# A graph layer and a mixture-of-experts FFN on one core: a re-timed schedule, another order of the table stores, single tiles last

## What was changed

- The model's durations for TensorE steps, gathers and record loads are replaced.
- The short last tile is normalised second instead of last; the table is 25 whole tiles in size, and every store to it writes whole tiles. The short tile of x is loaded in two parts, 48 rows and 5.
- The second raw batch is normalised inside the scheduled part, by ACT alone (12 rows; the first batch still has 8 on ACT and 4 on DVE).
- The counts that tell where the records of the second and third dense unit begin move into the scheduled part, beside the sixth build group.
- The path flag is set after the first third of the first batch's statistics.
- Weight loads and the second block of records wait until the whole table is stored; the linear layer's weights have a semaphore of their own.
- The gathered pair of tiles 17 and 18 becomes two units of one tile.

```diff
-GATHERED = [Unit("G", 0, 0, 1, P)] + [Unit("G", i, 2 * i - 1, 2, PAIR) for i in range(1, 10)]
+GATHERED = [Unit("G", 0, 0, 1, P)] + [Unit("G", i, 2 * i - 1, 2, PAIR) for i in range(1, 9)]
+GATHERED += [Unit("G", 9, 17, 1, P), Unit("G", 10, 18, 1, P)]
...
-    now, clock, gather = 34.0, 3.4, {}
+    now, clock, gather = 32.0, 33.5, {}
...
-        clock += 1.25 * len(quad(b, i))
-        gather[b] = clock + 3.0 if b >= RAW_BATCHES else 37.0 + 5.0 * b
+        if b >= RAW_BATCHES:
+            clock += 1.3 * len(quad(b, i))
+        gather[b] = clock + 2.8 if b >= RAW_BATCHES else (38.0, 51.0)[b]
...
+    put("dve", 39.0, "rowstats", 1)
+    put("act", 44.0, "rows", 1)
+    put("dve", 44.6, "rowshifts", 1)
...
-            return 1.45 if name == "batch" else 0.95
+            return 1.65 if name == "batch" else 1.13
...
-        return {"mult": 0.86 * half, "merge": 0.5 * len(batches_of(u)), "lin": 1.72 * half,
-                "turn": 0.44 * half, "l1a": 2.2 * half, "l1b": 1.75 * half, "l1c": 1.75 * half,
-                "l2": 1.9 * half, "tgt": 0.25, "spr": 0.86 * half, "l3": 3.2 * half}[name]
+        return {"mult": 0.86 * half, "merge": 0.48 * len(batches_of(u)), "lin": 1.86 * half,
+                "turn": 0.65 * half, "l1a": 2.75 * half, "l1b": 1.9 * half, "l1c": 1.9 * half,
+                "l2": 2.1 * half, "tgt": 0.35, "spr": 1.0 * half, "l3": 3.8 * half}[name]
...
+            if of == COUNT_AT:
+                for w in range(1, len(DENSE)):
+                    put("dve", begin - 3.9, "count", w)
+                    put("pe", now, "counted", w)
+                    put("dve", now + 0.1, "begin", w)
...
-        groups = [(4 * g, 4) for g in range(6)] + [(N_TILES - 1, 1)]
+        groups = [(0, 4), (N_TILES - 1, 1)] + [(4 * g, 4) for g in range(1, 6)]
...
-        ACT_TILES = (3, 3, 3, 3, 3, 3, 1)
-        ACT_ROWS = 8
+        ACT_TILES = (3, 1, 3, 3, 3, 3, 3)
+        ACT_ROWS = (8, 12)
...
             load_records(0)
+            sp.wait_ge(s_table, 16 * len(groups))
+            load_linear()
+            load_records(1)
             load_weights()
...
-                if n == 4:
-                    act.dma_start(table[t0 * P:(t0 + n) * P, :].rearrange("(t p) d -> p t d", p=P),
-                                  xn_all[:, t0:t0 + n, :]).then_inc(s_table, 16)
-                else:
-                    act.dma_start(table[t0 * P:N_NODES, :], xn_all[0:TAIL, t0, :]).then_inc(s_table, 16)
+                act.dma_start(table[t0 * P:(t0 + n) * P, :].rearrange("(t p) d -> p t d", p=P),
+                              xn_all[:, t0:t0 + n, :]).then_inc(s_table, 16)
...
+                    if b == 0 and i == 0:
+                        choose_path()
...
-            row_statistics(0)
-            choose_path()
             row_shifts(0)
-            for b in range(1, RAW_BATCHES):
-                row_statistics(b)
-                row_shifts(b)
-            for v in range(1, len(DENSE)):
-                count_smaller(v)
-            for v in range(1, len(DENSE)):
-                begin_windows(v)
```

More of the change, by code:

```diff
@@ L20 @@
 N_CHUNKS = -(-N_EDGES // P)
+WHOLE = TAIL // 16 * 16
 TAIL_EDGES = N_EDGES - (N_CHUNKS - 1) * P
@@ L91, in users_of @@
     return [u for u in GATHERED if b in batches_of(u)]
+COUNT_AT = 5
 GROUPS = [(v, g) for v in range(len(DENSE)) for g in range(-(-WINDOWS[v] // GROUP))]
@@ L166, in piece_ready @@
             v, g = GROUPS[k]
-            t = 24.0 + 0.75 * (REC0[v] + g // 4 * BLOCK + BLOCK)
+            loaded = REC0[v] + g // 4 * BLOCK + BLOCK
+            t = 30.0 + 0.8 * max(0, loaded - BLOCK) + (6.0 if loaded > 2 * BLOCK else 0.0) + 2.0
             t = max(t, after(("build", k - 1), 1.6)) if k else t
@@ L263 @@
 ORDER, UNITS = schedule()
+STAGES = [item[0] for item in ORDER["pe"]]
+COUNTED_BEHIND = STAGES[:STAGES.index("counted")].count("batch")
 class WorkingSet:
@@ L271, in build @@
           ew1, b1, sw2, ew2, b2, sw3, ew3, b3, gate_w, gate_b, out, force_general=False):
-    table = nc.dram_tensor("normalised_rows", [N_NODES, D], F32)
+    table = nc.dram_tensor("normalised_rows", [N_TILES * P, D], F32)
     assert len(UNITS) == len(GATHERED) + len(DENSE)
@@ L318, in build @@
         thresholds = sb("thresholds", [P, THRESH])
+        smaller = sb("smaller", [P, THRESH, LOOK])
         smaller_n = sb("smaller_n", [P, len(DENSE), THRESH])
@@ L340, in build @@
         falling = dense_flat[:, COLS + N_CHECK:COLS + 2 * N_CHECK]
-        smaller = dense_flat[:, 2 * COLS:2 * COLS + THRESH * LOOK].rearrange("p (n i) -> p n i", i=LOOK)
         ident = sb("ident", [P, P])
@@ L426, in build @@
         s_w = sem("s_w")
+        s_linear = sem("s_linear")
         s_pad = sem("s_pad")
@@ L496, in build @@
         s_gen_add = sem("s_gen_add")
-        ACT_TILES = (3, 3, 3, 3, 3, 3, 1)
-        ACT_ROWS = 8
-        N_LOADS = 13
+        ACT_TILES = (3, 1, 3, 3, 3, 3, 3)
+        ACT_ROWS = (8, 12)
+        N_LOADS = 11
         block = ctx.enter_context(nc.Block())
@@ L532, in _ @@
                     sp.wait_ge(s_pad, 1)
-                    sp.dma_start(x_sb[0:TAIL, t0, :], x[t0 * P:N_NODES, :]).then_inc(s_x[g], 16)
+                    for lo, hi in ((0, WHOLE), (WHOLE, TAIL)):
+                        sp.dma_start(x_sb[lo:hi, t0, :],
+                                     x[t0 * P + lo:t0 * P + hi, :]).then_inc(s_x[g], 16)
             sp.dma_start(nxt_i[:, 0:N_CHECK - 1], nxt[:, CHECK0:N_CHUNKS - 1]).then_inc(s_nxt, 16)
@@ L552, in load_records, with load_linear @@
                             "p t c -> p (t c)"), rec[bass.ds(at, P), :]).then_inc(s_records[i], 16)
+            def load_linear():
+                sp.dma_start(gnn_b_sb[:, :], gnn_b.to_broadcast([P, D])).then_inc(s_linear, 16)
+                sp.dma_start(gnn_wt_sb[:, :, :],
+                             gnn_wt.rearrange("(k p) n -> p k n", p=P)).then_inc(s_linear, 16)
             def load_weights():
                 sp.wait_ge(s_pad, 2)
-                load(gnn_b_sb[:, :], gnn_b.to_broadcast([P, D]))
-                load(gnn_wt_sb[:, :, :], gnn_wt.rearrange("(k p) n -> p k n", p=P))
                 load(gate_w_sb[:, :, :], gate_w.rearrange("(k p) n -> p k n", p=P))
@@ L580, in _ @@
             load_records(0)
+            sp.wait_ge(s_table, 16 * len(groups))
+            load_linear()
+            load_records(1)
             load_weights()
             stored = 0
-            for i in range(1, len(BLOCKS)):
+            for i in range(2, len(BLOCKS)):
                 load_records(i)
@@ L641, in _ @@
             with pool.Else():
-                pool.wait_ge(s_row_normed, RAW_BATCHES)
-                pool.wait_ge(s_row_normed_v, RAW_BATCHES)
+                pool.wait_ge(s_row_normed, 1)
+                pool.wait_ge(s_row_normed_v, 1)
+                for i in range(QUADS):
+                    pool.wait_ge(s_rows[QUADS + i], rows_wait(1, i))
                 with pool.Fori(0, COLS // GEN) as g:
@@ L664, in store_table @@
                 act.wait_ge(s_normed, g + 1)
-                act.wait_ge(s_normed_v, min(g + 1, 6))
-                if n == 4:
-                    act.dma_start(table[t0 * P:(t0 + n) * P, :].rearrange("(t p) d -> p t d", p=P),
-                                  xn_all[:, t0:t0 + n, :]).then_inc(s_table, 16)
-                else:
-                    act.dma_start(table[t0 * P:N_NODES, :], xn_all[0:TAIL, t0, :]).then_inc(s_table, 16)
+                act.wait_ge(s_normed_v, g + 1 if g == 0 else g)
+                act.dma_start(table[t0 * P:(t0 + n) * P, :].rearrange("(t p) d -> p t d", p=P),
+                              xn_all[:, t0:t0 + n, :]).then_inc(s_table, 16)
             def normalise_rows(b):
@@ L677, in normalise_rows @@
                 act.wait_ge(s_row_shift, b + 1)
-                for j in range(b * BATCH, b * BATCH + ACT_ROWS):
+                for j in range(b * BATCH, b * BATCH + ACT_ROWS[b]):
                     last = act.activation(rows[:, j, :], rows[:, j, :], ACT.Identity,
@@ L695, in _ @@
             store_table(len(groups) - 1)
-            for b in range(RAW_BATCHES):
-                normalise_rows(b)
+            normalise_rows(0)
             def copy_windows(b):
@@ L785, in _ @@
                         copy_windows(q)
+                    elif name == "rows":
+                        normalise_rows(q)
                     elif name == "built":
@@ L816, in count @@
                 pe.wait_ge(s_smaller_n, v + 1)
-                pe.matmul(u.hid_ps[v % 2][:, v * THRESH:(v + 1) * THRESH], ones[:, :],
+                pe.matmul(window_ps[:, D + v * THRESH:D + (v + 1) * THRESH], ones[:, :],
                           smaller_n[:, v, :], start=True, stop=True).then_inc(s_counted, 1)
@@ L831, in _ @@
             pe.transpose(u.mid_ps[0:1, 0:P], fault[:, :], ident[:, :]).then_inc(s_fault_t, 1)
-            for v in range(1, len(DENSE)):
-                count(v)
             pe.wait_ge(s_flag, 1)
@@ L839, in select_batch @@
                     pe.wait_ge(s_windows, b)
```

(60 more changed lines are left out.)

## What the kernel has to compute

```python
N, EDGES, D, E = 3125, 50000, 256, 4        # dst is sorted, about 16 edges for a node
x1  = x + segment_sum(layernorm(x)[src] * edge_weight[:, None], dst, N) @ W.T + b
xn  = layernorm(x1)
sh  = relu(relu(xn @ sW1 + sb1) @ sW2 + sb2) @ sW3 + sb3                  # 256 -> 256 -> 128 -> 256
ex  = [relu(relu(xn @ eW1[e] + eb1[e]) @ eW2[e] + eb2[e]) @ eW3[e] + eb3[e] for e in range(E)]
                                                                          # 256 -> 128 -> 64 -> 256
gates = softmax(xn @ gW + gb)               # the two largest of four, softmax over them again
out = x1 + sh + sum(top2_weight[e] * ex[e])
```

## The kernel as it stood

| | |
|---|---|
| time, median of 3 runs | 462.17 us (459.71 to 463.34) |
| the profiled execution's own time | 461.1 us |
| its span | 459.3 us |
| PE busy | 364.1 us (79%) |
| POOL busy | 311.4 us (68%) |
| DVE busy | 232.0 us (51%) |
| ACT busy | 149.9 us (33%) |
| 284 gathers from the table, one | 1009 ns, with idle time before them 93.8 us in all |
| mean DMA rate | 116 GB/s |

### One profiled run, no edit

The page is one execution under the profiler, slowest core; times in us unless marked ns, Lnnn a source line. Parts: engine busy times, 40 slices in busy tenths (PEclk is TensorE's granted clock), DMA queues, the critical chain, the costliest instruction groups (busy, mean ns, idle before and its releaser), DMA issues.

```text
span 459.3 us, 7311 instructions
## 1 busy us (share of the span) xinstructions
PE 364.1 (79%) x2362; PEld 289.4 (63%) x2362; DVE 232.0 (51%) x886; ACT 149.9 (33%) x310; POOL 311.4 (68%) x319
## 2 busy tenths in 40 slices
PE   0010487899998999799999999999968778697585
PEld 0000366788787887677888878788847555474473
DVE  6989899503278755725148465624323241333221
ACT  1636135203315523331025353413223132231231
POOL 7763787777777777777777777777777777770000
PEclk9999999899999999999999999999997979979979
DMA  7996434444344354434333434343343433430000
GB/s 216 367 306 201 92 86 94 111 111 102 107 115 96 92 129 104 128 106 119 105 99 103 123 101 128 99 127 106 102 130 105 124 104 103 128 102 14 23 1 29
DMA packets 48837, 53.24 MB, mean 116 GB/s; under 512 B 27768, under 2 KB 38684, under 8 KB 48796
## 3 DMA queue, kind: packets, MB, share of 16 engines
q0 software_dynamic: 14784, 40.39, 30.6%
q1 hardware_dynamic: 30406, 9.14, 8.3%
q10 hardware_dynamic: 3606, 3.20, 2.0%
HBM read 46.30 MB, written 6.40 MB: 115 GB/s over the span
## 4 chain that ended last, share of the span: by engine, by line
PE 64%; DVE 20%; issue 10%; ACT 3%; DMA 1%; DVEq 0%; ACTq 0%
PE hid_ps L943 14%; PE agg_ps L894 11%; PE window_ps L849 7%; PE build_ps L882 6%; PE tok_ps L984 5%; PE mid_ps L929 3%; PE tok_ps L973 3%; PE tok_ps L982 3%; PE tok_ps L985 2%; PE hid_ps L952 2%; PE hid_ps L956 2%; PE agg_ps L867 2%; PE agg_ps L910 2%; PE mid_ps L921 2%; DVE stats L1075 2%
## 5 line engine op out<-in xcount | busy, mean ns | idle before, releaser
L637 POOL DMA_INDIRECT rows<-normalised_rows,src_all x284 | 286.4, 1009 | 93.8 <-issue 93.8
L894 PE MATMUL agg_ps<-dense,xn_all 128*128 128x256 f32 (+1 forms) x300 | 64.6, 365 | 1.1 <-ACT dense L714 1.1
L894 PEld LDWEIGHTS agg_ps<-dense,xn_all 128*128 128x128 f32 x300 | 53.3, 192 | 8.5 <-issue 2.1
L943 PE MATMUL hid_ps<-xt,ew_sb 128*128 128x256 f32 (+2 forms) x208 | 46.4, 376 | 0.0
L882 PE MATMUL build_ps<-high_node,low_1h 128*128 128x125 f32 x282 | 40.0, 287 | 7.8 <-DVE high_node L1323 4.5
L762 ACT ACTIVATE h<-hid_ps,b_sb 128x256 f32<-128x256 f32 (+2 forms) x78 | 31.5, 457 | 40.1 <-PE hid_ps L943 40.1
L882 PEld LDWEIGHTS build_ps<-high_node,low_1h 128*128 128x128 f32 x282 | 37.0, 200 | 11.1 <-DVE high_node L1323 6.1
L1343 DVE TENSOR_TENSOR x<-agg_ps,x_sb 128x512 f32<-128x512 f32 (+1 forms) x13 | 8.7, 668 | 68.6 <-PE agg_ps L910 38.3
L943 PEld LDWEIGHTS hid_ps<-xt,ew_sb 128*128 128x128 f32 x208 | 39.0, 198 | 6.4 <-issue 2.1
L849 PE MATMUL window_ps<-rows,select 128*32 128x256 f32 x616 | 40.8, 396 | 0.6 <-DVE select L1271 0.6
L704 ACT ACTIVATE windows<-window_ps 128x256 f32<-128x256 f32 (+1 forms) x26 | 10.0, 383 | 82.1 <-PE window_ps L849 82.1
(11 more groups left out here) (143 smaller groups left out, 556.3 us busy)
## 6 DMA issues: line engine op xcount, KB each, us to landing
rows<-normalised_rows,src_all POOLq DMA_INDIRECT x284
x_sb<-in_x SPq DMA_DIRECT2D x6, 512.0 KB, 8.8
normalised_rows<-xn_all ACTq DMA_DIRECT2D x6, 512.0 KB
out<-y SPq DMA_DIRECT2D x11, 256.0 KB
records<-in_rec SPq DMA_DIRECT2D x144, 1.5 KB, 4.6
ew_sb<-in_ew SPq DMA_DIRECT2D x1, 512.0 KB
rows<-in_x,src_first POOLq DMA_INDIRECT x24
gnn_wt_sb<-in_gnn_wt SPq DMA_DIRECT2D x1, 256.0 KB
```

What stands on the lines that cost most here:

```text
L637: pool.indirect_dma_start(rows[:, b % RING * BATCH + pos, :], None, table[:, :], bass.IndirectOffsetOnAxis(ap=src_all[:, c:c + 1], axis=0) ...
L894: last = pe.matmul(dense_ps[:, k * PAIR:k * PAIR + tok], xn_all[:, h, k * P:(k + 1) * P], dense[:, h, 0:tok], start=(h == 0 and k == 0), s ...
L943: last = pe.matmul(by_half(u.hid_ps[b % 2])[:, m % 2, 0:tok], w, u.xt[:, k, 0:tok], start=(k == 0), stop=(k == KD - 1))
```

## A guess before measuring

The prediction took back-to-back POOL gathers and a late-starting, then nearly full TensorE as the bounds, with a tail behind the last gather; 5 + 11 - 3 + 6 = 19, rounded to 20, gave 442 us, between 432 and 456.

## On the chip

Faster: a run takes 2.6% less time than it did.

The changed kernel takes 449.80 us (449.0 to 451.1) against 462.05 (the median of four runs; the 462.17 above is that of three), a ratio of 0.9743 with a 95% interval of 0.9698 to 0.9789. The profiled execution took 449.92 us, its span is 448.2: 11.1 less than the 459.3 before.

The account below looks back on a forecast made before the run.

Parts of the forecast that it names:

- A better order: Behind the last gather: the last batch's selector is ready eleven microseconds after the gathers ended; better order recovers 6 us.
- Single tiles in the tail: Last unit: a single tile halves the work, saving about 11 us; the penultimate tile beside it gives back perhaps 3.
- The gap before the gathers: POOL's 7.53 us idle before the first table gather: most comes back, some 5 us, through earlier table stores and path flag.
- TensorE 8 to 10 us earlier: Kernel start: second raw batch and two window counts leave the first product's way; needed for TensorE to use earlier gathers.
- A fixed order makes TensorE wait: Order drawn for gathers from 33.5 waits at later batches; one unit more costs about 8 us: about 468, slower chance 0.05.

## Review

### Why the prediction was right in direction and too large

The main cause is the order of TensorE's work, which the model draws from new, mostly longer durations of its steps. With the new durations (steps, gathers, record loads) as the only change the kernel took 452.07 us instead of some 462, a ratio of 0.9789 (0.9729 to 0.9850), so most of the whole change's 0.9743. With only the old step durations put back into the changed kernel it took 467.99. The prediction was 442 us with a range of 432 to 456; 449.80 lies within, but of the forecast gain of 20 us 12.3 came.

- **A better order, forecast at 6 us:** mis-sized; this term was nearly the whole gain, 9.7 us of span with the durations as the only change. There the last batch is taken up at 416.69 instead of 425.26, next to its last gather, issued at 413.63. With the whole change TensorE reached the last batch 8.4 us behind the model's plan; before the change it was 33.9. That the new durations are those of the trace isn't shown: in full work of the kernel before, a pair's last layer held TensorE for 3.5 us (295.83 to 299.32) and a batch for 1.43 (291.33 to 292.76); the model had 3.2 and 1.45 and now has 3.8 and 1.65, so the new ones lie above these rows.
- **Single tiles in the tail, forecast at 11 less 3:** this is the step that failed. The halving is there (first layer 7.15 to 2.94 us, part of it by a granted clock of 0.86 before and 1.00 after in that stretch), but from the last batch to the end it is 34.0 us before and 33.5 after, and 32.9 with the pair and the new durations alone. The last tile's first layer starts 21.3 us behind its batch, because the rest of the short dense unit and the other single tile stand before it on TensorE. With the pair put back the ratio was 0.9743, as with the singles (0.9683 to 0.9804), and single tiles alone took 465.39 us against some 462. Run one after another, a single tile takes 17.7 us from its merge to the next unit's first product, so two of them take some 35 us, as an estimate.
- **The gap before the gathers, forecast at 5 us:** right in size for the stream (it ended 4.89 us earlier), wrong in what it is worth. With the new front (table stores, raw batch, counts, flag, weight loads) and the single tiles, but the old durations, the last gather was issued at 403.58, 8.9 us earlier than before, and the kernel took 463.32. In the order before, the gathers were not the limit that the prediction made of them: TensorE came to each batch 7.5 to 23.1 us behind the issue of its last gather. The new order makes them one: in the changed kernel TensorE waits for gathers at five batches between 260 and 340 us, and 52% of the chain that ended last is POOL. So an earlier stream can pay there; with the new durations the front takes the time from 452.07 to 451.79 with the pair and from 453.80 to 449.80 with the singles, but the intervals of the ratios overlap, so these few microseconds stay unresolved.
- **TensorE 8 to 10 us earlier, called needed:** it began 14.9 us earlier (53.31 to 38.38), but an 11.34 us wait took that back, behind twelve raw rows that ScalarE normalised from 57.48 to 63.48 ahead of a build's copy. For 4.0 of the 6.2 us that these rows waited, VectorE ran the two window counts: they left the way to the first product, as forecast, and came to stand before the sixth build group. At the fifth batch both kernels stand at 99 us. So the whole gain arose behind that point.
- **A fixed order makes TensorE wait (the way to a slower result):** such waits exist in the changed kernel, 4.8 us in all at the five batches, and are small beside what the order brings.

A second explanation fell too: that dense work, now kept for late, fills TensorE's waits. With the last dense unit moved ahead of the last four gathered units the kernel took 448.93 us. What the order can't do without is two units in flight: in that kernel, with one unit at a time from the last dense unit on, it took 474.46, although the last batch was taken at 412.47, earlier than in the changed kernel.

What stays open: how much of the 9.7 us comes from interleaved units and how much from batches taken on time, since both follow from the same durations. In the list that `schedule()` draws for the kernel before, the last dense unit and the three gathered units behind it follow one after the other; with the new durations as the only change the last dense unit overlaps the gathered units on either side, while the last pair still runs alone. Nor was it tried what the new step durations bring without the new gather times, or whether durations exactly as in the trace do as well as these longer ones.

### What to carry to other kernels

Where engines follow a fixed order that a model draws, check the model's durations against the trace before changing the work itself, and try longer ones. Here the new step durations, 8 to 25% longer on most large steps (1.9 to 2.1, 2.2 to 2.75, 3.2 to 3.8), made the difference between 467.99 and 449.80 us in the changed kernel. An earlier transfer can pay only once the engine arrives at the data on time; compare the landing of the data with the start of its user before counting on it, and again after the order has changed, as the limit may have moved. A smaller last tile is worth little where other work stands before it, and a last unit that is split needs something to run beside it, or its halves' chains add up.

### What the runs showed of the hardware

In these traces idle time between the short steps of a unit comes with a lower granted clock, so it costs more than the wait itself. From 350 us to the end, the kernel with one unit at a time had a mean granted clock of 0.90 and 92.02 us of TensorE work, its base with two units 0.98 and 85.16: of about 22 us in the spans (472.5 and 450.1), 6.9 are longer products. In single rows, with only the step durations put back, eight first-layer products of a pair take 1.97 us at 332.07, in full work at a granted clock of 1.00, and 3.76 at 383.52, at 0.50, shortly after waits of 0.69, 3.43 and 0.69 us (TensorE's timeline of that kernel):

```profile
332.07 1.97 PE L973 MATMUL hid_ps<-xt,sw_sb 128*128 128x256 f32 x8
...
383.52 3.76 PE L973 MATMUL hid_ps<-xt,sw_sb 128*128 128x256 f32 x8
```

These are the two levels, 2.4 and 1.2 GHz, and the times differ by a factor of 1.9. The Trainium skill, page "TensorE: Matmul & The Clock Gate", section "What's actually happening", says that the array's clock is gated by how busy the engine has been and knows a half and a full rate; the two rows agree with it.
